# A base inverse moved to GpSimd, two copies moved to ScalarE, and a new order on TensorE

## The chip, the core and the metric

One core of one Trainium2 chip runs the kernel. The metric is device time in microseconds: 972.38 us before, the median of 3 runs (970.90 to 973.85).

## What is computed

Two layers over 16 sequences of 256 tokens with 128 features. The first attention is a linear recurrence whose state is updated token by token; it fills roughly the first half of the time and the change does not touch it. What follows it is:

```
x = layernorm(x + L0_attn(x))
x = layernorm(x + L0_ffn(x))      # gelu(x U1 V1 + b1) U2 V2 + b2
x = layernorm(x + L1_attn(x))     # gated delta rule, 2 heads of 64
x = layernorm(x + L1_ffn(x))      # a 128x128 product, by Fourier transform in the reference

# L1_attn, per token t: xp = silu(conv(x Win)); q, k normalised; a, b = mean of sigmoids
S = a * (S - b * (S k) k^T) + b * v k^T
out = S q
```

## The kernel before

The part that the change touches comes after the recurrence of the first layer. It takes the 16 sequences in 8 pairs. The delta rule of the second layer is solved in chunks of 128 tokens: for each chunk and head (8 "solves" in a pair) the inverse of a triangular 128x128 matrix is needed. It is built by a base inverse of the eight 16x16 blocks on the diagonal of each solve, all 64 blocks side by side on 64 partitions, and three merges (levels 4, 5 and 6) on TensorE.

**Four stages, four pairs at a time.** `run` calls `body` on each engine for 11 iterations (three written out, a loop of four, four written out). In one iteration pair n goes through `dense` (layernorm, feed-forward, the projection `in_mm`, the convolution), pair e = n-1 through `entry` (gates, q and k, the Gram products, the weights `ap`), pair l = n-2 through `inverse`, and pair r = n-3 through `rest` (the chunk products, the output projection and the last layernorm). `dense` is in iterations 0 to 7, `entry` in 1 to 8, `inverse` in 2 to 9, `rest` in 3 to 10.

**What sets the order.** Each engine has its own queue, written out by hand in `body`; an instruction waits on semaphores, and all behind it on that engine wait too. No planner chooses anything.

**How an inverse passes through the engines.** VectorE's `weights(0)` and `weights(1)` (L843) write `ap` from the two Gram products `gram(0)` and `gram(1)` of TensorE. When the last of them is done, SyncE sends the diagonal blocks to DRAM (L491, 8 transfers) and back into `diag` (L493), which raises `diag_in`. In the next iteration `base_inverse` makes 15 steps over j. Each step has a multiplication (L827) and a subtraction (L830), and each of the two waits for the one before it by the semaphore `base_step`; its size is (j+1)(15-j) elements on 64 partitions: 15, 28, 39, 48, 55, 60, 63, 64, and down again to 15. Between the steps VectorE does other work: after five steps the copies `rst` (L852), after eight the sum of squares and `n2m` (L858, L860) and `rhs` (L864). The last subtraction raises `dinv_ready`. SyncE then writes `dinv` to DRAM (L483) and back into `tt` as diagonal blocks (L486, 8 transfers), which raises `tt_in`. TensorE waits for it before the transposes of L1565, copies of them go to `ti`, and the levels follow: `a_times_t`, `t_times_m` and `turn_t`, with `masked` and `merged` (L813, L818) on VectorE between them. Level 6 has two copies on VectorE: L944 (`mh`, raises `m1_ready`) and L953 (the last block of `tt`, raises `ttf`), each two instructions.

**GpSimd** has in this part only the powers for the layernorms (`ln_power`, L604), the power `rn` for the norms of q and k (L611, it waits for `n2m`), and two instructions that clear `dinv` and `tt` (L625, L628).

**TensorE** ends an iteration with `in_mm`, `gram(1)`, `out_mm`, `t_times_m(6)` and the transposes for `tok4`, and begins the next with `turn` (transposes of `x_tok`), `u_chunk(0)`, the gates `ab_mm`, `hidden(0)`, `hidden(1)`, the q and k products `qk_mm`, then `r_mm`, `nr_mm` (waits for `rst`), `hidden(2)`, `hidden(3)`, `u_chunk(1)` (waits for `rhs`), `w2_mm`, the sums `a64_mm` (wait for `kqt`, which VectorE makes from `rn` at L872).

Of the kernel before, what the change touches and what calls it, by code (L numbers as in the profile page):

```python
# [16 lines left out]
ALU = mybir.AluOpType  # L17
# [4 lines left out]
P = 128  # L22
# [86 lines left out]
def layers_kernel(nc, xT, mats, consts, Wf1, Wf2, Wg, Wo1, Wo2, U1t, V1, U2t, V2, cols, out):  # L109
    ctx = ExitStack()  # L110
    with ctx:
# [390 lines left out]
        def _(pool):  # L502
# [103 lines left out]
            def body(pair, alt, live):  # L606
                (n, e, l, r), (dense, entry, inverse, rest) = pair, live
                if entry:

                    pool.wait_ge(G["n2_max"], e + 1)  # L610
                    pool.tensor_tensor(rn[:], n2m[:], halfpow[:], ALU.pow).then_inc(G["rn_ready"], 1)  # L611
                if dense:
                    ln_power(n, 1, 0)
                if rest:
                    ln_power(r, 0, 1)
                if dense and more(n):
                    ln_power(n + 1, 0, 0)
                if entry:

                    if rest:  # L620
                        pool.wait_ge(G["u_mm"], CH * (r + 1))
                    if not isinstance(e, int) or e > 0:
                        pool.wait_ge(G["tt_in"], 16 * DIAG * e)
                    ds = slice(0, DIAG * SOLVES)
                    pool.tensor_tensor(dinv.rearrange("p i j -> p (i j)").rearrange("p (a b) -> p a b", b=P),  # L625
                                       C[ds, CONST["eye0"]:CONST["eye0"] + BASE * BASE // P, :],
                                       zeros[ds, :].unsqueeze(1).to_broadcast([DIAG * SOLVES, BASE * BASE // P, P]), ALU.add)
                    pool.memset(tt[alt[1]], 0.0).then_inc(G["base_step"], 1)  # L628
                if rest:
                    ln_power(r, 1, 1)  # L630
# [4 lines left out]
        def _(v):  # L635
# [170 lines left out]
            def body(pair, alt, live):  # L806
# [13 lines left out]
                def base_inverse(js):  # L820

                    for j in js:
                        w = BASE - 1 - j
                        prod = dprod[:, 0:(j + 1) * w].rearrange("p (c t) -> p c t", t=w)
                        below = dinv[:, 0:j + 1, j + 1:BASE]
                        v.wait_ge(G["base_step"], l * (2 * BASE - 2) + 2 * j + 1)
                        v.tensor_tensor(prod, diag[:, j:j + 1, j + 1:BASE].to_broadcast([DIAG * SOLVES, j + 1, w]),  # L827
                                        dinv[:, 0:j + 1, j:j + 1].to_broadcast([DIAG * SOLVES, j + 1, w]), ALU.mult).then_inc(G["base_step"], 1)
                        v.wait_ge(G["base_step"], l * (2 * BASE - 2) + 2 * j + 2)
                        v.tensor_tensor(below, below, prod, ALU.subtract).then_inc(G["dinv_ready" if j == BASE - 2 else "base_step"], 1)  # L830

# [13 lines left out]
                if inverse:  # L845
                    v.wait_ge(G["diag_in"], 16 * (l + 1))
                    base_inverse(range(0, 5))
# [5 lines left out]
                if inverse:  # L853
                    base_inverse(range(5, 8))
# [11 lines left out]
                if inverse:  # L866
                    base_inverse(range(8, BASE - 1))
# [73 lines left out]
                if inverse:  # L941
                    for g in range(GROUPS):
                        v.wait_ge(G["m1_mm"], INV * (l + 1) - GROUPS + g + 1)
                        v.tensor_copy(mh[HALF:P, GSL[g]], bank[4 + g][HALF:P, :GS * HALF].rearrange("p (k t) -> p k t", k=GS)).then_inc(G["m1_ready"], 1)  # L944
# [5 lines left out]
                if inverse:  # L950
                    for g in range(GROUPS):
                        v.wait_ge(G["x_mm"], INV * (l + 1) - GROUPS + g + 1)
                        v.tensor_scalar(tt[pl][0:HALF, GSL[g], HALF:P], bank[4 + g][0:HALF, :GS * HALF].rearrange("p (k t) -> p k t", k=GS),  # L953
                                        -1.0, None, ALU.mult).then_inc(G["ttf"], 1)
# [11 lines left out]
        def _(a):  # L966
# [128 lines left out]
            def body(pair, alt, live):  # L1095
# [23 lines left out]
                if rest:  # L1119
                    u_out(0)  # L1120
                if entry:
                    a.wait_ge(G["ab_mm"], e + 1)
                    a.activation(sa, bank[3][:], ACT.Sigmoid, bias=col[:, BA:BA + 1])
                    a.activation(sbt, bank[2][:], ACT.Sigmoid, bias=col[:, BB:BB + 1]).then_inc(G["sab"], 1)  # L1124
                if inverse:

                    a.activation(x2s[alt[2]], x2T[alt[2]], ACT.Copy).then_inc(G["x2s_ready"], 1)
# [34 lines left out]
                if rest:  # L1162
                    a.wait_ge(ln_tr[1], r + 1)
                    a.activation(x3T, bank[7][:], ACT.Copy).then_inc(G["x3_ready"], 1)
                if dense:
                    a.wait_ge(G["in_mm"], n + 1)
                    a.activation(conv.rearrange("p a n -> p (a n)"), bank[1][:], ACT.Identity, bias=col[:, CONVB:CONVB + 1],
                                 scale=col[:, CONVW + TAPS - 1:CONVW + TAPS]).then_inc(G["conv0"], 1)
                if rest:
                    a.wait_ge(G["out_mm"], r + 1)  # L1170
                    a.activation(cell, bank[6][:], ACT.Identity, bias=col[:, B3:B3 + 1]).then_inc(G["outf_ready"], 1)
                if dense:
                    a.wait_ge(G["conv1"], (TAPS - 1) * (n + 1))
                    a.activation(sg, conv.rearrange("p a n -> p (a n)"), ACT.Sigmoid).then_inc(G["sgx"], 1)
# [3 lines left out]
        def _(pe):  # L1178
# [231 lines left out]
            def body(pair, alt, live):  # L1410
# [65 lines left out]
                if rest:  # L1476
                    pe.wait_ge(G["ttf"], GROUPS * (r + 1))
                    pe.wait_ge(G["bv_ready"], r + 1)
                    u_chunk(0)
                if entry:  # L1480

                    pe.wait_ge(G["xp_ready"], e + 1)
                    if not isinstance(e, int) or e > 0:
                        pe.wait_ge(G["ap_ready"], SOLVES // 2 * e)
                    mm(bank[3][:], Wm("WaT"), xp)
                    mm(bank[2][:], Wm("WbT"), xp).then_inc(G["ab_mm"], 1)
                if dense:
# [3 lines left out]
                if entry:  # L1491

                    pe.wait_ge(G["sab"], e + 1)
                    for a in range(TILES):
                        x = mm(bank[2 + a // 2][:, a % 2 * 2 * P:(a % 2 + 1) * 2 * P], tile(xp, a),
                               W[:, W_AT["WqT"]:W_AT["WqT"] + 2, :])
                    x.then_inc(G["qk_mm"], 1)
                if rest:
# [7 lines left out]
                    x.then_inc(G["r_mm"], 1)  # L1506

# [99 lines left out]
                if entry:  # L1607
                    pe.wait_ge(G["ap_ready"], SOLVES // 2 * e + 2)
                    gram(1)
# [3 lines left out]
                if inverse:  # L1613
                    t_times_m(6)
                if rest:
# [43 lines left out]
```

## Time and profile before

| | |
|---|---|
| median of 3 runs | 972.38 us |
| the profiled execution, its own time | 974.96 us |
| its span, first to last instruction | 973.2 us |
| TensorE busy (matmuls) | 769.3 us, 79% |
| VectorE busy | 627.3 us, 64% |
| GpSimd busy | 378.6 us, 39% |
| ScalarE busy | 321.7 us, 33% |
| mean granted clock of TensorE | 0.91 of full speed |

Read it as two halves: up to about 500 us the recurrence of the first layer, then the 11 iterations. TensorE's granted clock has two levels, 1.2 and 2.4 GHz; the mean tells how often it was at the lower one. The span is 1.8 us shorter than the execution's own time, and that execution was 2.6 us above the median.

### The profile page before, as it was taken

To read this page: it belongs to the slowest core of one execution; us is meant where nothing else is said; L and a number is where in the kernel's file an instruction comes from. 1 tells how busy PE (TensorE), PEld (TensorE's weight loads), DVE (VectorE), ACT (ScalarE), POOL (GpSimd) and SP (SyncE) were. 2 spreads that over 40 slices of the span, in tenths; PEclk is the share of its full clock that TensorE was granted. 3 is DMA by queue.
4 is the path that set the end of the run, shared out by engine and by line. 5 is a ranking of instruction groups with operands and counts; after the bars stand their busy time and mean duration, and the time that the engine had idled before them with its cause. 6 is when DMAs were issued, how large, how long until landed. Compare 5 with 4: busy or idle time off the path is not lost.

```text
span 973.2 us, 11144 instructions
## 1 busy us (share of the span) xinstructions
PE 769.3 (79%) x3758; PEld 524.6 (54%) x3758; DVE 627.3 (64%) x1556; ACT 321.7 (33%) x462; POOL 378.6 (39%) x422
## 2 busy tenths in 40 slices
PE   2687878878797988998566688988898889869484
PEld 1344444434355767777333456665657575647362
DVE  0368787877786667664523675787777777766352
ACT  1752525252534340010324243434343433312110
POOL 0367667676768888775001111111111212111000
PEclk9789999999997999999678798999999999979595
DMA  5000000000000000000000000000000101010100
GB/s 197 0 1 0 1 0 1 0 1 0 1 1 1 1 1 0 1 1 1 0 0 1 3 9 6 6 4 20 3 21 1 21 1 22 1 22 1 22 11 11
DMA packets 25220, 9.62 MB, mean 10 GB/s; under 512 B 19520, under 2 KB 24720, under 8 KB 24912
## 3 DMA queue, kind: packets, MB, share of 16 engines
q1 hardware_dynamic: 25168, 8.99, 3.7%
q8 instruction: 25, 0.41, 0.2%
q14 instruction: 27, 0.22, 0.1%
HBM read 5.83 MB, written 3.15 MB: 9 GB/s over the span
## 4 chain that ended last, share of the span: by engine, by line
PE 36%; issue 22%; DVE 20%; POOL 13%; ACT 3%; DMA 3%; SPq 2%; POOLq 0%; DVEq 0%; ACTq 0%
PE bank L1180 22%; PE bank L1306 5%; POOL Z L562 3%; PE bank L1313 3%; DVE S L732 2%; POOL Z L559 2%; DVE Z L724 2%; PE bank L1302 2%; DVE work L791 2%; POOL rn L611 1%; POOL rstdF L604 1%; SPq L491 1%; DVE work L843 1%; DMA work<-blocks 1%; DVE work L830 1%
## 5 line engine op out<-in xcount | busy, mean ns | idle before, releaser
L1180 PE MATMUL bank<-work 128*128 128x128 f32 (+4 forms) x1280 | 153.9, 294 | 52.8 <-DVE work L852 18.5
L1180 PEld LDWEIGHTS bank<-work 128*128 128x128 f32 (+2 forms) x1280 | 128.9, 181 | 93.7 <-issue 22.2
L1180 PE MATMUL bank<-work,C 128*128 128x128 f32 (+5 forms) x448 | 156.3, 460 | 19.5 <-DVE work L675 7.0
L559 POOL TENSOR_TENSOR Z<-S,work 128x576 f32<-128x576 f32 x80 | 103.0, 1287 | 50.8 <-DVE S L732 50.5
L1306 PE MATMUL bank<-Z,C 128*128 128x512 f32 x160 | 90.9, 651 | 39.8 <-POOL Z L559 39.8
L1180 PEld LDWEIGHTS bank<-work,C 128*128 128x128 f32 (+1 forms) x448 | 85.2, 204 | 67.7 <-issue 28.1
L732 DVE TENSOR_REDUCE S<-Z 128x64 f32<-128x320 f32 (+1 forms) x176 | 106.9, 608 | 13.0 <-DVE Z L728 0.5
L604 POOL TENSOR_TENSOR rstdB<-vepsB,halfpow 128x4 f32<-128x4 f32 x16 | 16.1, 1009 | 194.0 <-DVE vepsB L786 194.0
L562 POOL TENSOR_TENSOR Z<-S,work 128x320 f32<-128x320 f32 x96 | 75.5, 787 | 27.7 <-DVE S L732 27.0
L724 DVE TENSOR_TENSOR Z<-bank,work 128x512 f32<-128x512 f32 x80 | 54.9, 686 | 40.7 <-PE bank L1306 40.6
L604 POOL TENSOR_TENSOR rstdF<-vepsF,halfpow 128x4 f32<-128x4 f32 x16 | 16.9, 1055 | 156.7 <-DVE vepsF L786 156.7
L1313 PE MATMUL bank<-Z,C 128*128 128x256 f32 x192 | 63.8, 415 | 17.4 <-POOL Z L562 15.4
L1180 PE MATMUL bank<-work,w 128*128 128x512 f32 x128 | 66.4, 657 | 3.5 <-ACT work L1106 2.8
L728 DVE TENSOR_TENSOR Z<-bank,work 128x256 f32<-128x256 f32 x96 | 40.6, 423 | 43.8 <-PE bank L1313 41.8
L611 POOL TENSOR_TENSOR rn<-n2m,halfpow 128x16 f32<-128x16 f32 x8 | 23.2, 2902 | 95.8 <-DVE n2m L860 95.8
L1306 PEld LDWEIGHTS bank<-Z,C 128*128 128x128 f32 x160 | 28.9, 199 | 55.7 <-POOL Z L559 53.1
L1180 PE MATMUL bank<-W,work 128*128 128x128 f32 (+1 forms) x256 | 52.1, 328 | 1.4 <-ACT work L1124 1.4
L1302 PE MATMUL bank<-work,C 128*128 128x256 f32 x160 | 50.9, 400 | 0.1
L1180 PEld LDWEIGHTS bank<-W,work 128*128 128x128 f32 x256 | 44.3, 215 | 6.8 <-ACT work L1124 5.0
L1180 PEld LDWEIGHTS bank<-work,w 128*128 128x128 f32 x128 | 25.5, 210 | 35.1 <-issue 25.7
L1309 PEld LDWEIGHTS bank<-work,C 128*128 128x128 f32 x192 | 40.3, 212 | 6.1 <-issue 1.3
L1313 PEld LDWEIGHTS bank<-Z,C 128*128 128x128 f32 x192 | 29.8, 195 | 25.0 <-POOL Z L562 24.8
(179 smaller groups left out, 1353.4 us busy)
## 6 DMA issues: line engine op xcount, KB each, us to landing
xtb<-in_xT_dram SPq DMA_DIRECT2D x1, 2048.0 KB
out_dram<-work SPq DMA_DIRECT2D x8, 256.0 KB, 2.3
C<-in_consts_dram SPq DMA_DIRECT2D x1, 1600.0 KB
blocks<-work SPq DMA_DIRECT2D x64, 8.0 KB, 1.5
work<-blocks SPq DMA_DIRECT2D x64, 8.0 KB, 1.7
W<-in_mats_dram SPq DMA_DIRECT2D x1, 832.0 KB
work<-blocks SPq DMA_DIRECT2D x8, 64.0 KB, 2.2
blocks<-work SPq DMA_DIRECT2D x8, 64.0 KB, 2.0
```

What stands on the lines that cost most here:

```text
L559: pool.tensor_tensor(Z4[h][:], S[h][:].unsqueeze(3).to_broadcast([P, BH, D0, RANK + 1]), A4[p][:, ns, :].unsqueeze(2).to_broadcast([P, BH, ...
L562: pool.tensor_tensor(Z[h][:], S[h][:].unsqueeze(3).to_broadcast([P, BH, D0, 5]), A[p][:, k, bs, :].unsqueeze(2).to_broadcast([P, BH, D0, 5 ...
L604: pool.tensor_tensor(rstd[st][:], veps[st][:], halfpow[:, 0:TILES].unsqueeze(2), ALU.pow).then_inc(ln_pow[st], 1)
L611: pool.tensor_tensor(rn[:], n2m[:], halfpow[:], ALU.pow).then_inc(G["rn_ready"], 1)
L724: v.tensor_tensor(z[:, :, :, 0:RANK], bank[h][:].rearrange("p (b v y) -> p b v y", y=RANK, v=D0), B4[p][:, ns, :].unsqueeze(2).to_broadcas ...
L728: v.tensor_tensor(z[:, :, :, 0:4], bank[h][:, 0:4 * BH * D0].rearrange("p (b v y) -> p b v y", y=4, v=D0), B[p][:, k, BH * h:BH * h + BH, ...
L732: v.tensor_reduce(S[h][:], z[:], AX.X, ALU.add).then_inc(s_ready[h], 1)
L1180: return pe.matmul(o, w, x, start=start, stop=stop)
L1302: nc.tensor.matmul(bank[h][:].rearrange("p (n e y) -> p n e y", e=2, y=4)[:, :, :, 2:4], K("sum8"), vm4[p][:, ns, :, :].rearrange("p b v ( ...
L1306: nc.tensor.matmul(bank[h][:].rearrange("p (n y) -> p n y", y=RANK), K("sum8"), Z4[h][:, :, :, 0:RANK].rearrange("p b v y -> p (b v) y"), ...
L1309: nc.tensor.matmul(bank[h][:, 0:4 * BH * D0].rearrange("p (n y) -> p n y", y=4)[:, :, 2:4], K("sum8"), vm[p][:, k, bs, :, :].rearrange("p ...
L1313: nc.tensor.matmul(bank[h][:, 0:4 * BH * D0], K("sum8"), Z[h][:, :, :, 0:4].rearrange("p b v y -> p (b v) y"), start=False, stop=True, ski ...
```

## The change

`base_inverse` goes to GpSimd's queue, unchanged but for the engine, eight steps ahead of the power `rn` and seven behind it. The copies to `mh` and to the last block of `tt` go to ScalarE's queue, `mh` between `x3T` and the convolution's first term, the block of `tt` behind `outf`. ScalarE's `u_out(0)` goes behind the two sigmoids. On TensorE `u_chunk(0)` goes behind the gates, `qk_mm` behind `r_mm`, and `gram(1)` behind `out_mm` and `t_times_m(6)`.

```diff
@@ GpSimd, body
+                def base_inverse(js):
+                    for j in js:
+                        w = BASE - 1 - j
+                        prod = dprod[:, 0:(j + 1) * w].rearrange("p (c t) -> p c t", t=w)
+                        below = dinv[:, 0:j + 1, j + 1:BASE]
+                        pool.wait_ge(G["base_step"], l * (2 * BASE - 2) + 2 * j + 1)
+                        pool.tensor_tensor(prod, ..., ALU.mult).then_inc(G["base_step"], 1)
+                        pool.wait_ge(G["base_step"], l * (2 * BASE - 2) + 2 * j + 2)
+                        pool.tensor_tensor(below, below, prod, ALU.subtract).then_inc(...)
+                if inverse:
+                    pool.wait_ge(G["diag_in"], 16 * (l + 1))
+                    base_inverse(range(0, 8))
                 if entry:
                     pool.wait_ge(G["n2_max"], e + 1)
                     pool.tensor_tensor(rn[:], n2m[:], halfpow[:], ALU.pow).then_inc(G["rn_ready"], 1)
+                if inverse:
+                    base_inverse(range(8, BASE - 1))
@@ VectorE, body
-                def base_inverse(js): ...
-                if inverse:
-                    v.wait_ge(G["diag_in"], 16 * (l + 1))
-                    base_inverse(range(0, 5))
                 if rest:
                     (rst copies)
-                if inverse:
-                    base_inverse(range(5, 8))
                 (n2, n2m, rhs)
-                if inverse:
-                    base_inverse(range(8, BASE - 1))
...
-                (copies to mh, ahead of weights(1); copies to tt, ahead of the statistics of tok4)
@@ ScalarE, body
-                if rest:
-                    u_out(0)
                 if entry:
                     (sigmoids sa, sbt)
+                if rest:
+                    u_out(0)
...
                 if rest:
                     (x3T)
+                if inverse:
+                    for g in range(GROUPS):
+                        a.wait_ge(G["m1_mm"], INV * (l + 1) - GROUPS + g + 1)
+                        a.activation(mh[HALF:P, ...], bank[4 + g][HALF:P, ...], ACT.Copy).then_inc(G["m1_ready"], 1)
                 (conv0, outf)
+                if inverse:
+                    for g in range(GROUPS):
+                        a.wait_ge(G["x_mm"], INV * (l + 1) - GROUPS + g + 1)
+                        a.activation(tt[alt[2]][0:HALF, ..., HALF:P], bank[4 + g][0:HALF, ...],
+                                     ACT.Copy, scale=-1.0).then_inc(G["ttf"], 1)
                 (sg)
@@ TensorE, body
 turn(x_tok);  - u_chunk(0);  ab_mm;  + u_chunk(0);  hidden(0), hidden(1)
 - qk_mm;  r_mm;  + qk_mm;  nr_mm;  hidden(2), hidden(3) ...
 in_mm;  - gram(1);  out_mm;  t_times_m(6);  + gram(1);  tok4
```

## Rows read from the trace of the kernel before

**Rows 1.** TensorE in order of time: start, length, shape; then idle and its releaser
```profile
663.21 1.88 PE L1180 MATMUL bank<-work,w 128*128 128x512 f32 x4
...
712.56 3.54 PE L1180 MATMUL bank<-work,w 128*128 128x512 f32 x4
...
726.80 1.04 PE L1565 MATMUL bank<-C,work 128*128 128x128 f32 x8
728.09 2.05 PE L1180 MATMUL bank<-work 128*128 128x128 f32 x16 [0.25 <-ACT work L1149]
...
747.27 1.13 PE L1180 MATMUL bank<-work 64*128 64x256 f32 x8 [1.40 <-DVE work L843]
...
749.95 1.15 PE L1180 MATMUL bank<-work 128*64 128x64 f32 x16 [0.49 <-DVE work L944]
...
753.56 1.10 PE L1180 MATMUL bank<-work 128*128 128x64 f32 x8 [1.45 <-DVE work L953]
```

**Rows 2.** VectorE in order of time, iterations 5 and 6
```profile
709.23 0.17 DVE L827 TENSOR_TENSOR work<-work 64x15 f32<-64x15 f32 x1 [1.80 <-DMA work<-blocks]
...
718.19 0.18 DVE L830 TENSOR_TENSOR work<-work 64x15 f32<-64x15 f32 x1
...
747.13 2.30 DVE L938 SCALAR_TENSOR_TENSOR work<-bank,col,work 128x510 f32<-128x510 f32 x3
749.46 0.77 DVE L944 COPY work<-bank 64x256 f32<-64x256 f32 x2
750.26 1.29 DVE L843 TENSOR_TENSOR work<-bank,work 128x512 f32<-128x512 f32 x2
...
759.15 0.17 DVE L827 TENSOR_TENSOR work<-work 64x15 f32<-64x15 f32 x1 [1.72 <-DMA work<-blocks]
```

**Rows 3.** SyncE's queue in order of time
```profile
718.55 0.53 SPq L483 DMA_DIRECT2D blocks<-work  x1
...
751.73 3.96 SPq L491 DMA_DIRECT2D blocks<-work  x8
```

**Rows 4.** TensorE's weight loads in order of time
```profile
726.37 0.14 PEld L1565 LDWEIGHTS bank<-C,work 128*128 128x128 f32 x1 [0.24 <-DMA work<-blocks]
```

**Rows 5.** GpSimd's groups by form: count, busy us, mean ns, idle before
```profile
L611 POOL TENSOR_TENSOR rn<-n2m,halfpow 128x16 f32<-128x16 f32 x8 | 23.2, 2902 | 95.8 <-DVE n2m L860 95.8
...
L513 POOL TENSOR_TENSOR work<-work 128x512 f32<-128x512 f32 x8 | 10.2, 1279 | 0.1
...
L597 POOL TENSOR_TENSOR work<-S,work 128x64 f32<-128x64 f32 x2 | 0.6, 296 | 1.2 <-PE bank L1180 0.9 <-DVE S L732 0.3
```

**Rows 6.** GpSimd in order of time: two instructions, the second waiting for the first
```profile
335.48 0.73 POOL L534 TENSOR_TENSOR work<-work 128x256 f32<-128x256 f32 x1
336.28 0.72 POOL L536 TENSOR_TENSOR work<-work 128x256 f32<-128x256 f32 x1
```

**Rows 7.** VectorE in order of time, the base inverse of iteration 9
```profile
905.56 0.17 DVE L827 TENSOR_TENSOR work<-work 64x15 f32<-64x15 f32 x1 [1.57 <-DMA work<-blocks]
...
913.17 0.18 DVE L830 TENSOR_TENSOR work<-work 64x15 f32<-64x15 f32 x1
```

**Rows 8.** VectorE's and ScalarE's groups by form from 520 us on
```profile
L891 DVE TENSOR_TENSOR work<-work,bcol 128x512 f32<-128x512 f32 x8 | 5.5, 682 | 0.0
```
```profile
L1111 ACT ACTIVATE work<-bank 128x256 f32<-128x256 f32 x16 | 6.1, 384 | 44.5 <-PE bank L1180 44.4
```

**Rows 9.** TensorE in order of time, iteration 9
```profile
921.09 1.97 PE L1565 MATMUL bank<-C,work 128*128 128x128 f32 x8 [4.74 <-DMA work<-blocks]
922.89 2.69 PE L1180 MATMUL bank<-work 128*128 128x128 f32 x16
```

**Rows 10.** Stretches: us, busy PE, PEld, DVE, ACT, POOL; then clock, DMA
```profile
705.00:710.00 5.00, 5.00 (x22) 2.84 (x22) 2.03 (x8) 3.58 (x6) 1.01 (x1) 1.00 0.29 74
710.00:715.00 5.00, 3.26 (x15) 1.62 (x14) 4.50 (x18) 2.39 (x5) 0.14 (x1) 0.76 0.00 0
```

**Rows 11.** One line of GpSimd: shortest, median and longest of its instructions
```profile
L562 POOL TENSOR_TENSOR Z<-S,work x96: 733/744/1428, 291.2 to 447.2; 128x320 f32<-128x320 f32 x96
```

More of the change, by code:

```diff
@@ L607, in body @@
                 (n, e, l, r), (dense, entry, inverse, rest) = pair, live
+                def base_inverse(js):
[4 more added lines that the diff above has]
+                        pool.wait_ge(G["base_step"], l * (2 * BASE - 2) + 2 * j + 1)
+                        pool.tensor_tensor(prod, diag[:, j:j + 1, j + 1:BASE].to_broadcast([DIAG * SOLVES, j + 1, w]),
+                                        dinv[:, 0:j + 1, j:j + 1].to_broadcast([DIAG * SOLVES, j + 1, w]), ALU.mult).then_inc(G["base_step"], 1)
+                        pool.wait_ge(G["base_step"], l * (2 * BASE - 2) + 2 * j + 2)
+                        pool.tensor_tensor(below, below, prod, ALU.subtract).then_inc(G["dinv_ready" if j == BASE - 2 else "base_step"], 1)
+                if inverse:
+                    pool.wait_ge(G["diag_in"], 16 * (l + 1))
+                    base_inverse(range(0, 8))
                 if entry:
@@ L818, in merged @@
                         v.tensor_tensor(ti[:, GSL[g]], ti[:, GSL[g]], quad(bank[4 + g][:]), ALU.subtract).then_inc(G["ti_ready"], 1)
[L820 to L830, printed above, removed]
                 def scans(h, src):
@@ L940, in body @@
                                                ALU.mult, ALU.add).then_inc(G["conv1"], 1)
[L941 to L944, printed above, removed]
                 if entry:
@@ L949, in body @@
                     v.tensor_tensor(xp, conv.rearrange("p a n -> p (a n)"), sg, ALU.mult).then_inc(G["xp_ready"], 1)
[L950 to L954, printed above, removed]
                 if rest:
@@ L1164, in body @@
                     a.activation(x3T, bank[7][:], ACT.Copy).then_inc(G["x3_ready"], 1)
+                if inverse:
+                    for g in range(GROUPS):
+                        a.wait_ge(G["m1_mm"], INV * (l + 1) - GROUPS + g + 1)
+                        a.activation(mh[HALF:P, g * GS:(g + 1) * GS], bank[4 + g][HALF:P, :GS * HALF].rearrange("p (k t) -> p k t", k=GS),
+                                     ACT.Copy).then_inc(G["m1_ready"], 1)
                 if dense:
@@ L1171, in body @@
                     a.activation(cell, bank[6][:], ACT.Identity, bias=col[:, B3:B3 + 1]).then_inc(G["outf_ready"], 1)
+                if inverse:
+                    for g in range(GROUPS):
+                        a.wait_ge(G["x_mm"], INV * (l + 1) - GROUPS + g + 1)
+                        a.activation(tt[alt[2]][0:HALF, g * GS:(g + 1) * GS, HALF:P], bank[4 + g][0:HALF, :GS * HALF].rearrange("p (k t) -> p k t", k=GS),
+                                     ACT.Copy, scale=-1.0).then_inc(G["ttf"], 1)
                 if dense:
@@ L1475, in body @@
                     turn(n, 0, 0, x_tok, bank[1])
[L1476 to L1479, printed above, removed]
                 if entry:
@@ L1486, in body @@
                     mm(bank[2][:], Wm("WbT"), xp).then_inc(G["ab_mm"], 1)
+                if rest:
+                    pe.wait_ge(G["ttf"], GROUPS * (r + 1))
+                    pe.wait_ge(G["bv_ready"], r + 1)
+                    u_chunk(0)
                 if dense:
@@ L1490, in body @@
                     hidden(1)
[L1491 to L1497, printed above, removed]
                 if rest:
@@ L1506, in body @@
                     x.then_inc(G["r_mm"], 1)
+                if entry:
+                    pe.wait_ge(G["sab"], e + 1)
+                    for a in range(TILES):
+                        x = mm(bank[2 + a // 2][:, a % 2 * 2 * P:(a % 2 + 1) * 2 * P], tile(xp, a),
+                               W[:, W_AT["WqT"]:W_AT["WqT"] + 2, :])
+                    x.then_inc(G["qk_mm"], 1)
+                if rest:
                     pe.wait_ge(G["rst_ready"], H1 * (r + 1))
@@ L1606, in body @@
                     mm(bank[1][:], Wm("WinT"), x2T[alt[0]]).then_inc(G["in_mm"], 1)
-                if entry:
-                    pe.wait_ge(G["ap_ready"], SOLVES // 2 * e + 2)
-                    gram(1)
                 if rest:
@@ L1614, in body @@
                     t_times_m(6)
+                if entry:
+                    pe.wait_ge(G["ap_ready"], SOLVES // 2 * e + 2)
+                    gram(1)
                 if rest:
```

## The prediction, made before the change was run

> **What bounds the kernel now.** The page's shares come first: TensorE is busy for 79% of the span, but that mixes two halves. The change touches only the second, so I went to the timelines of one steady iteration on TensorE, VectorE, GpSimd and SyncE, one after the other. The list of waits on TensorE is tempting there: it shows short gaps, each released by VectorE, 1.40 us ahead of `gram(1)`, 0.49 ahead of `t_times_m(6)`, 1.45 ahead of `u_chunk(0)` [rows 1], and a gap ahead of `nr_mm`, behind `rst`. The change aims at these gaps. Whether they set the iteration is another question, and the timelines answer it: there is a ring that goes once round per iteration and leaves hardly any room.
>
> Follow it from the transposes of L1565, which start at 726.80 [rows 1]. `weights(1)` ends at 750.26 + 1.29 = 751.55 [rows 2], 24.75 later. SyncE sends the diagonal at 751.73 [rows 3], and the base inverse begins at 759.15, released by the DMA [rows 2], 7.60 later. The base inverse of the iteration before takes from 709.23 to 718.19 + 0.18 = 718.37 [rows 2], 9.14. SyncE starts at 718.55 [rows 3], and the transposes come 8.43 after 718.37. Sum: 24.75 + 7.60 + 9.14 + 8.43 = 49.92, which is the iteration: the base inverse starts at 709.23 and 759.15, 49.92 apart. Of the 8.43, the weight load ahead of the transposes was itself released by the DMA at 726.37 [rows 4], so only some 0.4 to 0.6 is room. The gaps on TensorE are inside the ring's slack, except where they delay `weights(1)`.
>
> **The change part by part.**
>
> *The base inverse on GpSimd.* GpSimd's multiplications and additions take 296 ns for 64 elements and 1279 ns for 512 [rows 5]: 2.19 ns per element above 156 ns. The 15 steps have 30 instructions and 1360 elements in all: 30 x 0.156 + 1360 x 0.00219 = 7.66 us. Each instruction waits for the one before. The one such pair in the trace leaves 336.28 - (335.48 + 0.73) = 0.07 us [rows 6]; 30 of these are 2.10. So 9.76 us, 0.325 a step. No row has an instruction so short on 64 partitions, so this is bounded. From below: as fast as VectorE, whose 30 steps take 6.8 us (in iteration 9 the whole takes 913.17 + 0.18 - 905.56 = 7.79 [rows 7], of which `rst` and `rhs` are about 1.0). From above: VectorE's 512 elements with two inputs in SBUF take 682 ns [rows 8] against 1279, a ratio of 1.88, and 6.8 x 1.88 = 12.8 us. I take 9.76, as the 64-element row is the nearest.
>
> The Trainium skill, GPSIMD Engine Reference, section Performance versus the Vector engine, speaks against this move: it calls elementwise work on two inputs about twice as slow there. The ratio of the two 512-element rows agrees; by the page's own 1.96 the base inverse would be about 13 us, an estimate.
>
> *The power `rn` in the middle of it.* It takes 2.90 us [rows 5] plus one wait, 2.97. Before it ran on GpSimd while VectorE went on with the inverse; now it stands in the same queue, and the last seven steps, with SyncE's nine transfers behind them, wait for it. `n2m` should be there in time: `qk_mm` ends some 32 us into the ring, the sum of squares some 35, and GpSimd reaches `rn` at about 37. So from `diag_in` to `dinv_ready` it is 9.76 + 2.97 = 12.73 us in the seven inverses that have `rn` and 9.76 in the last: 98.9. Before, the eight stretches were 8.16, 10.17, five of 9.13 and 7.79 [rows 2, 7], together 71.8. That is **+27.1 us**, and all of it lies on the ring. Also queued behind GpSimd's wait for `diag_in` is the power for `dense`; its statistics come some 46 us into the ring, and GpSimd is free at 44, so nothing waits there.
>
> *A port in common.* GpSimd's 320-element product takes 733 ns at best and 1428 at worst [rows 11], while VectorE works beside it. Around the new base inverse VectorE has one operation with two SBUF inputs, L891, 0.68 us [rows 8]. The bounds are 0 and 0.7 us an iteration, 5.6 in all; I take 0, since VectorE is mostly waiting then. The Trainium skill, SBUF — State Buffer, section SBUF: two separate sides, says that such an operation and GpSimd lock each other out for a whole instruction; the spread of the 320-element row agrees, and the sum by it would lie near the upper bound if each L891 met a step.
>
> *The copies and `gram(1)`.* ScalarE's copy of 256 elements takes 0.384 us [rows 8]; it fits where ScalarE is idle. Queued behind the `mh` copies is the convolution's first term, which waits for `in_mm` anyway; behind the copies to `tt` is the sigmoid, which waits for the convolution. `in_mm` ends at 747.27 - 1.40 = 745.87 [rows 1]. Then come `out_mm` (1.1), `t_times_m(6)` (1.15) and `gram(1)` (1.13), which ends at about 749.25. The convolution on VectorE ends at 747.13 + 2.30 = 749.43 [rows 2], and `weights(1)` follows at once, since L944 with its 0.8 us no longer stands between. So `weights(1)` ends 0.8 us earlier. This holds in six passes (iterations 2 to 7): -4.8. In iteration 8 there is no convolution, and `gram(1)` comes behind 2.2 us of other work: `weights(1)` ends 1.9 us later. Together **-2.9 us**. If the cover failed (a copy late by 0.5 us), it would cost those 0.5 us per pass.
>
> *Room used up.* From `dinv_ready` to the transposes the eight passes show 7.37, 7.82, 7.83, 8.43, 7.82, 8.46, 11.24 and 7.74. With the ring longer, TensorE stands waiting each time, and the transfers' own 7.8 are left: -0.6, -0.65 and -3.4, **-4.7 us**.
>
> *The other moves.* `u_chunk(0)`, `qk_mm` and `rst` now run without a wait, and TensorE gains some 3 us up to `hidden(3)`. Two waits come in their place: about 1.3 us ahead of the gates (the product `xp`, 24.7 into the ring) and about 1.4 ahead of `a64_mm`, since `kqt` needs `rn`. TensorE then reaches the transposes at about 47.7. The transfers land at 23.95 + 7.6 + 12.73 + 7.8 = 52.1. What is gained turns into a wait of about 4.4 us for `tt_in`; these edits count nothing.
>
> *The clock.* Iteration 9 shows such a wait: 4.74 us idle, then the eight transposes take 1.97 us and the next sixteen products 2.69 [rows 9], against 1.04 and 2.05 at full clock [rows 1], 1.57 lost. Shorter gaps do it too: the stretch from 710 us has 0.76 of the clock after 1.00 [rows 10], and its four products took 3.54 us, where those of the iteration before took 1.88 [rows 1]. TensorE is without a gap from the transposes to `in_mm`, so a slow start there moves `weights(1)`. Seven new waits (iterations 2 to 8; iteration 9 had it) at 1.57: **+11.0 us**; the bounds are 0 and 11.6 (1.66 each, by the four products).
>
> Sum: 27.1 - 2.9 - 4.7 + 11.0 = +30.5 us. The profiled execution was 974.96, so the changed one would be 1005.5; the median lies 2.6 below it, so 972.4 + 30.5 = **1003 us**.
>
> **The rivals.**
>
> *GpSimd is quick enough (faster).* If a step took as little as on VectorE, the ring would close sooner. The point from which it decides: 30.5 us over 8 x 30 instructions are 0.127 each, so below 0.325 - 0.127 = 0.198 us a step the kernel is faster. At 0.17, the length of VectorE's shortest step, it would be 972.4 + 30.5 - 240 x 0.155 = 966, and without the waits the clock would stay up: about 955 to 960. For it speaks only that no row has these shapes; against it, the 296 ns row alone is above 0.198. 5%.
>
> *No clock loss.* The new wait might meet a clock that stays up: a gap of 1.45 us [rows 1] was followed by products at full clock. Then 972.4 + 19.5 = 992. Against it, the gap is three times as long. 20%.
>
> *GpSimd at VectorE's ratio.* A base inverse of 12.8 us adds 8 x 3.0 = 24 us: 1027. The 512-element rows speak for it, the 64-element row against. 12%.
>
> *No difference.* If the transfers' wait were hidden by something that I have missed, the gaps saved and the time added might cancel: 972. The ring leaves no room for it. 3%.
>
> **How the numbers follow.** The forecast has 60% and its own range is 996 to 1013. The range of 8 in 10 reaches to the case without clock loss, with a step cheaper by 0.02 us (-5), and upward most of the way to the ratio: 986 to 1024. What a measurement of this kernel can tell from no change is about 0.3%, 3 us. Faster 5%, same 3%, slower 92%.
>
> **What the changed profile would show.** GpSimd's steps of 0.22 to 0.37 us from start to start, 12 to 13 us from the first to the last with `rn` inside; iterations of about 53 to 54 us; a wait of 3 to 5 us for the DMA ahead of L1565, with a lower clock behind it; no gaps ahead of `t_times_m(6)`, `u_chunk(0)` and `nr_mm`; `weights(1)` right behind the convolution. The prediction is wrong if the steps are below 0.2 us, or if the transposes start without a wait.

## The result and the profile after

The changed kernel takes 999.66 us, the median of 4 runs (998.85 to 1000.47). The kernel before took 972.48 beside it. The ratio is 1.0274, with a 95% interval of 1.0253 to 1.0294: slower by 27 us. The profiled execution took 1000.47, its span is 998.7. The ratios here and below leave out one execution that was far slower than the others of its kernel, 986.31 us in the first kernel with the inverse cut in two.

First the place that the prediction calls the ring. TensorE in order of time, one pass from `nr_mm` to the gates of the next iteration (it answers to [rows 1, 9]; columns as there):

```profile
723.10 1.10 PE L1180 MATMUL bank<-work 128*128 128x64 f32 x8 [1.06 <-DVE work L865]
...
729.33 0.70 PE L1180 MATMUL bank<-work,C 128*128 128x256 f32 x2 [1.65 <-DVE work L871]
...
740.02 1.97 PE L1566 MATMUL bank<-C,work 128*128 128x128 f32 x8 [4.04 <-DMA work<-blocks]
741.82 3.78 PE L1180 MATMUL bank<-work 128*128 128x128 f32 x16
...
767.05 1.13 PE L1180 MATMUL bank<-work,W 128*128 128x512 f32 x2 [1.06 <-DVE work L944]
```

TensorE now waits 4.04 us for the DMA ahead of the transposes, and they and the next sixteen products take 1.97 + 3.78 us where [rows 1] have 1.04 + 2.05: near the lower of the clock's two levels. The gaps ahead of `gram(1)`, `t_times_m(6)` and `u_chunk(0)` are gone. Short ones stand ahead of the gates (for `xp`), `u_chunk(1)` (for `rhs`) and `a64_mm` (for `kqt`).

GpSimd in order of time, one base inverse (it answers to VectorE's in [rows 2]):

```profile
719.65 0.21 POOL L616 TENSOR_TENSOR work<-work 64x15 f32<-64x15 f32 x1 [4.29 <-DMA work<-blocks]
719.94 0.21 POOL L619 TENSOR_TENSOR work<-work 64x15 f32<-64x15 f32 x1
...
724.78 0.31 POOL L619 TENSOR_TENSOR work<-work 64x64 f32<-64x64 f32 x1
725.06 2.89 POOL L627 TENSOR_TENSOR rn<-n2m,halfpow 128x16 f32<-128x16 f32 x1
727.93 0.30 POOL L616 TENSOR_TENSOR work<-work 64x63 f32<-64x63 f32 x1
...
732.42 0.22 POOL L619 TENSOR_TENSOR work<-work 64x15 f32<-64x15 f32 x1
```

From 719.65 to 732.64 it is 12.99 us, with `rn` in the middle and no idle time ahead of it; before it was 9.14. VectorE around `weights(1)` (it answers to [rows 2]):

```profile
762.90 2.30 DVE L937 SCALAR_TENSOR_TENSOR work<-bank,col,work 128x510 f32<-128x510 f32 x3
765.12 1.28 DVE L849 TENSOR_TENSOR work<-bank,work 128x512 f32<-128x512 f32 x2
```

`weights(1)` follows the convolution at once. Next, TensorE's waits over the second half, summed by what ended them (us in total, times, longest). Before:

```profile
PE bank L1180 <- DVE work L852: 18.5, 8, 6.5
PE bank L1180 <- DVE work L953: 7.3, 6, 1.5
PE bank L1180 <- DVE work L843: 7.2, 6, 1.4
...
PE bank L1565 <- DMA work<-blocks: 4.7, 1, 4.7
```

After:

```profile
PE bank L1566 <- DMA work<-blocks: 33.6, 8, 12.1
PE bank L1180 <- DVE work L871: 16.5, 6, 5.2
PE bank L1180 <- DVE work L865: 8.7, 8, 2.6
```

The waits that the change aimed at (L852 is `rst`, L953 the block of `tt`, L843 `weights`) have shrunk. The largest part of TensorE's idle time is at the DMA now, 33.6 us, and 25 us are at `kqt` and `rhs` (L871, L865). Last, stretches from one start of the transposes to the next, with the sum over the seven passes (columns as in [rows 10]). Before, then after:

```profile
676.84:726.80 49.96, 44.55 (x296) 32.48 (x294) 38.48 (x131) 19.50 (x31) 8.63 (x7) 0.97 0.06 12
726.80:776.10 49.30, 43.00 (x295) 31.79 (x294) 38.52 (x131) 19.51 (x31) 8.66 (x7) 1.00 0.06 11
...
sum 343.65, PE 287.93 PEld 214.54 DVE 246.57 ACT 116.99 POOL 52.32; mean PE 41.13 PEld 30.65 DVE 35.22 ACT 16.71 POOL 7.47
```

```profile
686.85:740.02 53.17, 44.85 (x294) 33.24 (x295) 32.33 (x99) 20.92 (x35) 16.53 (x37) 0.96 0.06 10
740.02:794.05 54.03, 46.05 (x295) 34.45 (x295) 31.46 (x96) 21.03 (x35) 16.55 (x37) 0.94 0.05 10
...
sum 365.41, PE 295.79 PEld 223.94 DVE 192.86 ACT 127.34 POOL 106.69; mean PE 42.26 PEld 31.99 DVE 27.55 ACT 18.19 POOL 15.24
```

The seven passes are 21.8 us longer. TensorE does the same products in them and is busy 7.9 us longer: that is the clock. VectorE loses 53.7 us of work, and it buys nothing.

By the prediction's terms, up to the last start of the transposes (921.09 before, 946.21 after, 25.1 later; the first `diag_in` itself comes 1.3 us earlier):

| part of the ring, us | before | after | difference | predicted |
|---|---|---|---|---|
| base inverse, eight | 71.8 | 101.3 | +29.5 | +27.1 |
| `dinv_ready` to the transposes, eight | 66.7 | 57.8 | -8.9 | -4.7 |
| transposes to SyncE's send behind `weights(1)`, seven | 168.3 | 174.4 | +6.1 | -2.9 + 11.0 = +8.1 |
| `weights(1)` to `diag_in`, and the first `diag_in` | | | -1.6 | 0 |

### The profile page after: what moved, and what is told of

It reads as the page before. It is cut to its first block, busy times and chain, and to the rows that moved or that the text cites. A ratio compares the mean times of both kernels' runs of the same rounds, so it can differ in the third digit from the quotient of the medians.

```text
span 998.7 us, 11148 instructions
## 1 busy us (share of the span) xinstructions
PE 777.4 (78%) x3758; PEld 534.2 (53%) x3758; DVE 569.8 (57%) x1284; ACT 333.5 (33%) x494; POOL 441.4 (44%) x662
## 4 chain that ended last, share of the span: by engine, by line
PE 32%; issue 19%; POOL 18%; DVE 18%; DMA 5%; SPq 4%; ACT 3%; POOLq 1%; DVEq 0%; ACTq 0%
PE bank L1180 19%; PE bank L1306 5%; POOL Z L562 3%; PE bank L1313 3%; POOL work L619 3%; POOL work L616 3%; SPq L491 2%; DMA work<-blocks 2%; DVE S L750 2%; POOL Z L559 2%; DVE work L809 2%; DVE Z L742 2%; DMA blocks<-work 2%; PE bank L1302 2%; DVE work L937 2%
## 5 line engine op out<-in xcount | busy, mean ns | idle before, releaser
L1180 PE MATMUL bank<-work 128*128 128x128 f32 (+4 forms) x1280 | 158.1, 299 | 22.7 <-DVE work L865 8.7
L1180 PEld LDWEIGHTS bank<-work 128*128 128x128 f32 (+2 forms) x1280 | 136.2, 188 | 62.3 <-issue 31.7
L1306 PE MATMUL bank<-Z,C 128*128 128x512 f32 x160 | 88.3, 634 | 39.9 <-POOL Z L559 39.9
L562 POOL TENSOR_TENSOR Z<-S,work 128x320 f32<-128x320 f32 x96 | 75.5, 787 | 27.9 <-DVE S L750 27.2
L1180 PE MATMUL bank<-work,w 128*128 128x512 f32 x128 | 61.7, 616 | 3.2 <-ACT work L1096 2.6
L616 POOL TENSOR_TENSOR work<-work 64x15 f32<-64x15 f32 (+7 forms) x120 | 31.4, 262 | 58.9 <-DMA work<-blocks 50.7
L831 DVE TENSOR_TENSOR work<-bank,C 128x512 f32<-128x512 f32 x32 | 22.1, 691 | 60.2 <-PE bank L1180 60.2
L1180 PE MATMUL bank<-W,work 128*128 128x128 f32 (+1 forms) x256 | 54.8, 341 | 0.0
```

The source lines that it names most:

```text
L562: pool.tensor_tensor(Z[h][:], S[h][:].unsqueeze(3).to_broadcast([P, BH, D0, 5]), A[p][:, k, bs, :].unsqueeze(2).to_broadcast([P, BH, D0, 5 ...
L616: pool.tensor_tensor(prod, diag[:, j:j + 1, j + 1:BASE].to_broadcast([DIAG * SOLVES, j + 1, w]), dinv[:, 0:j + 1, j:j + 1].to_broadcast([D ...
L1180: return pe.matmul(o, w, x, start=start, stop=stop)
L1306: nc.tensor.matmul(bank[h][:].rearrange("p (n y) -> p n y", y=RANK), K("sum8"), Z4[h][:, :, :, 0:RANK].rearrange("p b v y -> p (b v) y"), ...
```

## The experiments

The theory on trial: the ring sets the time; it got longer by the base inverse on GpSimd with `rn` inside it, and the clock behind TensorE's new wait added to that. The rivals: the other moves matter, or the clock does not.

**One part alone (two kernels).** The first is the changed kernel with the inverse back on VectorE in its old three pieces, the second the kernel before with only the inverse moved.

```diff
 VectorE, in the changed kernel
+                if inverse:
+                    v.wait_ge(G["diag_in"], 16 * (l + 1))
+                    base_inverse(range(0, 5))
                 (rst)
+                (base_inverse(range(5, 8)))
                 (n2, n2m, rhs)
+                (base_inverse(range(8, BASE - 1)))
 GpSimd
-                (both pieces of base_inverse)
```

> The changed kernel with the base inverse back on VectorE, where it stood before; the copies on ScalarE and TensorE's new order stay. Ring theory: the changed kernel is slow because the base inverse on GpSimd, with the power rn inside it, lies on the ring from weights(1) over the base inverse to the transposes; without it the ring is about 23.9 + 7.6 + 9.1 + 7.2 to 7.8 = 48 to 48.5 us, so 958 to 968 us, faster than before. Rival, the new order on TensorE and the copies on ScalarE cost the time: 990 us or more. Rival, they do nothing either way: 972 us.

> The kernel before with only the base inverse moved to GpSimd; copies and order as before. Ring theory: the base inverse adds 29.5 us in eight passes, the room used up gives back some 9, the clock takes some 9, and the 0.8 us per pass that weights(1) gained is not there: 998 to 1008 us. Rival, the new order is to blame: 972 to 980 us.

Measured: the inverse alone takes 1003.51 us, ratio 1.0327 (1.0291 to 1.0363). All else without it takes 970.58, ratio 0.9971 (0.9955 to 0.9987). Against the 973.04 of the same batch these are +30.5 and -2.5; together +28.0, about the whole change's +27.2. In the inverse alone, TensorE's wait is there as in the changed kernel:

```profile
741.14 1.57 PE L1563 MATMUL bank<-C,work 128*128 128x128 f32 x8 [4.13 <-DMA work<-blocks]
```

So the loss is the inverse's, as predicted. But the other parts gained 2.5 us where 4 to 14 were expected. In order of time, TensorE of the first kernel shows a longer wait for `rst`:

```profile
711.04 1.22 PE L1182 MATMUL bank<-work 128*128 128x128 f32 x4 [3.86 <-DVE work L853]
712.05 3.62 PE L1182 MATMUL bank<-work,w 128*128 128x512 f32 x4
```

L853 is `rst`, and it stands on VectorE behind five steps that wait for `diag_in`. TensorE comes earlier and waits longer, at one place, and the four products behind it take 3.62 us instead of 1.88. That closes a second ring: `diag_in` 708.26, `nr_mm` 2.78 later, the transposes at 726.76 another 15.72 later, SyncE's send behind `weights(1)` at 750.76 and the next `diag_in` at 758.10: 49.84 us, about a pass of the kernel before (49.92). A gap saved on TensorE ahead of `rst` turns into a longer wait for `rst`.

**The length of the inverse (two kernels).** The power computed twice, or replaced by a product with zeros (which leaves the norms of q and k out and makes q and k zero).

```diff
 GpSimd, the first
                     pool.wait_ge(G["n2_max"], e + 1)
+                    pool.tensor_tensor(rn_twice[:], n2m[:], halfpow[:], ALU.pow)
                     pool.tensor_tensor(rn[:], n2m[:], halfpow[:], ALU.pow).then_inc(G["rn_ready"], 1)
 GpSimd, the second
-                    pool.tensor_tensor(rn[:], n2m[:], halfpow[:], ALU.pow).then_inc(G["rn_ready"], 1)
+                    pool.tensor_tensor(rn[:], n2m[:], zeros[:, 0:2 * SOLVES], ALU.mult).then_inc(G["rn_ready"], 1)
```

> The changed kernel with the power rn computed twice, the first time into a tile that nobody reads. Ring theory: 2.9 us more between the eighth and the ninth step of seven base inverses, so 7 x 2.9 = 20 us more: 1017 to 1024 us. Rival, what stands in GpSimd's queue is hidden behind TensorE's own work: 1000 us, within 3.

> The changed kernel with the power rn replaced by a product with zeros on GpSimd, so q and k are not normalised but zero: this part of the computation is left out. The instruction takes some 0.2 us in place of 2.9. Ring theory: 2.7 us less in seven base inverses, 19 us: 979 to 985 us. Rival, the power is hidden: 1000 us, within 3.

Measured: 1017.48 us, ratio 1.0453 (1.0427 to 1.0479), and 980.27, ratio 1.0085 (1.0063 to 1.0107). Against the kernel before beside them (973.04 and 971.88) these are +44.4 and +8.4, where the change alone has +27.2. A second power adds 7 x 2.92 = 20.4 us to the inverses and 17.2 to the time. The missing one takes 13.0 - 10.31 = 2.69 from each of seven inverses, 18.8, and 18.8 from the time. GpSimd in order of time, of the first kernel and of the second:

```profile
735.75 2.90 POOL L628 TENSOR_TENSOR rn_twice<-n2m,halfpow 128x16 f32<-128x16 f32 x1
738.61 2.90 POOL L629 TENSOR_TENSOR rn<-n2m,halfpow 128x16 f32<-128x16 f32 x1
```

```profile
712.75 0.22 POOL L627 TENSOR_TENSOR rn<-n2m,zeros 128x16 f32<-128x16 f32 x1
```

What stands between `diag_in` and `dinv_ready` comes out of the time nearly one to one. In the first kernel that is a sum of opposite terms: `kqt` needs `rn`, so TensorE's long waits move to `kqt` (36.7 us in seven waits, against 16.5 in six in the changed kernel), the way from `dinv_ready` to the transposes grows from 57.8 to 61.1 us, and in most passes the clock is up behind the transposes, so that from there to SyncE's send the seven passes take 166.6 us instead of 174.4. In the second these terms hardly change. The power in the inverse's midst is worth 19 us, two thirds of the loss.

**The clock.** Three products without use, ahead of the wait for `tt_in`, keep TensorE busy for most of the wait.

```diff
+                    for _ in range(3):
+                        mm(bank[4][:], K("ident"), C[:, 0:4, :])
                     pe.wait_ge(G["tt_in"], 16 * DIAG * (l + 1))
```

> The changed kernel with three extra products of 512 columns on TensorE (about 2.6 us at full clock, results overwritten by the transposes) ahead of the wait for tt_in. The wait there is 1.0 to 4.2 us in seven passes, so they cost little by themselves. If the lower clock behind the wait has the 9 us that I work out from the trace: 990 to 996 us. If the clock's part is not on the ring: 999 to 1004 us.

Measured: 997.09 us, ratio 1.0237 (1.0209 to 1.0265), 3.1 below the changed kernel's place. That difference is little above the noise, since the changed kernel's interval begins at 1.0253; what it consists of is read from the traces. TensorE in order of time:

```profile
733.91 2.74 PE L1180 MATMUL bank<-C 128*128 128x512 f32 x6
736.49 1.04 PE L1568 MATMUL bank<-C,work 128*128 128x128 f32 x8
737.78 2.05 PE L1180 MATMUL bank<-work 128*128 128x128 f32 x16 [0.25 <-ACT work L1139]
```

The transposes and the sixteen products are back at full clock. From the transposes to SyncE's send behind `weights(1)` the seven passes sum to 167.0 us against 174.4: 7.4 come back. Not all of it reaches the end: in some passes the fill itself holds the transposes (`dinv_ready` to the transposes 8.97 and 9.07 instead of 7.2; 61.5 in all instead of 57.8), and the way from the send to `diag_in` is 1.9 us longer in all, which stays unexplained. The clock is a cost of its own, and the time falls between the two expectations because the cure costs as well.

**The place of `gram(1)`.** The changed kernel with `gram(1)` ahead of `out_mm` and `t_times_m(6)` again.

```diff
 in_mm
+                (gram(1))
 out_mm;  t_times_m(6)
-                (gram(1))
```

> The changed kernel with gram(1) back ahead of out_mm and t_times_m(6) on TensorE. In iterations 2 to 7 weights(1) follows the convolution anyway, so nothing changes there; in iteration 8 gram(1) comes 2 us earlier: 997 to 1000 us. Rival, the place of gram(1) matters in every pass (it waits for weights(0) and holds out_mm and t_times_m(6) behind it, and so tok4 and the next iteration): 1003 us or more.

Measured: 1001.99 us, ratio 1.0323 (1.0294 to 1.0353); +30.1 against the kernel before beside it, 2.9 above the change. That lies between the two. The eight inverses sum to 107.3 us instead of 101.3, and GpSimd in order of time shows the reason:

```profile
617.69 2.90 POOL L627 TENSOR_TENSOR rn<-n2m,halfpow 128x16 f32<-128x16 f32 x1 [2.17 <-DVE n2m L861]
```

`rn` waits 2.17 us for `n2m`, and seven steps wait behind it. TensorE comes to `qk_mm` later, since it waits 2.47 us for `xp` ahead of the gates where the changed kernel waits 1.14, and with it comes the norm. The old order as such is not the reason. The kernel with the inverse alone has the whole old order, and there `rn` never waits:

```profile
L626 POOL TENSOR_TENSOR rn<-n2m,halfpow 128x16 f32<-128x16 f32 x7 | 20.3, 2895 | 0.0
```

There each of the seven inverses takes 13.0 us. So beside the other moves the late `gram(1)` keeps GpSimd from waiting, a wait that the kernel before's order does not have either, and it gains nothing by itself.

**The inverse on VectorE behind TensorE's products (three kernels).** The second ring asks for VectorE to give `rst` and `rhs` first. All three are the changed kernel with the inverse on VectorE:

```diff
 1: rst | steps 0-7 | n2, n2m, rhs | steps 8-14 | kqt
 2: rst | steps 0-1 | rhs, n2, n2m | steps 2-14 | kqt
 3: rst | steps 0-1 | rhs, n2, n2m | steps 2-8  | kqt | steps 9-14
```

> The changed kernel with the base inverse on VectorE, but behind the copies rst instead of five steps ahead of them: rst then needs no diagonal from the DMA. With the inverse on VectorE in its old place, TensorE waited up to 8.7 us for rst. Second-ring theory (the diagonal held back rst, and rst held back TensorE): the wait for rst goes, the ring is 24.0 + 7.5 + 8.5 + 7.3 to 7.8 = 47.3 to 47.8 us, TensorE's own way 47.9, so some 2 us per iteration less than before: 955 to 964 us. Rival, TensorE's own work is the bound: 968 to 972 us, as with the inverse in its old place.

> The changed kernel with the base inverse back on VectorE, rst ahead of it, rhs after its second step and the norm right behind rhs, the other thirteen steps after that, kqt last. Theory (the ring sets the time, and the new order on TensorE costs only where a product that VectorE owes TensorE stands behind the inverse in VectorE's queue): TensorE no longer waits for rst or rhs, a pass is 24.0 + 7.2 + 8.9 + 7.5 = 47.6 us, 956 to 968, the upper end if a wait of about 3.5 us ahead of a64 (for kqt) pulls the clock down. Rival (no order with the inverse on VectorE gains, as some wait always takes the place of the last one): 970 to 978.

> As the run before, but kqt stands ahead of the last six steps of the inverse. Theory: the wait ahead of a64 is gone (or below 1 us), the base inverse is 1.3 us longer (about 10.1) and TensorE waits some 3 us for the transfers: 966 to 976, later than the run before by 1.3 us a pass. Rival (the wait ahead of a64 and its clock are what costs): faster than the run before, 950 to 960.

Measured: 975.70 (1.0038; 1.0024 to 1.0052), 984.19 (1.0108; 1.0075 to 1.0140) and 975.56 (1.0018; 0.9998 to 1.0037). None gains; the third can't be told from the kernel before. TensorE in order of time, one pass of each:

```profile
713.63 1.96 PE L1180 MATMUL bank<-work 128*128 128x64 f32 x8 [4.43 <-DVE work L863]
715.39 5.08 PE L1180 MATMUL bank<-work,w 128*128 128x512 f32 x8
```

```profile
716.14 1.10 PE L1180 MATMUL bank<-work 128*128 128x64 f32 x8 [0.15 <-DVE work L857]
...
724.62 1.22 PE L1180 MATMUL bank<-work,C 128*128 128x256 f32 x2 [3.90 <-DVE work L871]
```

```profile
719.79 0.70 PE L1182 MATMUL bank<-work,C 128*128 128x256 f32 x2 [1.16 <-DVE work L871]
...
729.71 1.10 PE L1568 MATMUL bank<-C,work 128*128 128x128 f32 x8 [1.86 <-DMA work<-blocks]
```

The wait moves from `rst` to `rhs` (L863), then to `kqt` (L871), then it is cut in pieces. The theory's times are missed by the first two, and both are later even than their rivals said (972 and 978 at most). With 3.90 us of idle time in one place the clock falls: from `a64_mm` to the transposes it is 733.69 - 724.62 = 9.07 us, where the changed kernel needs 6.65 (729.33 to its end of work at 735.98). The third stands at the upper end of its expected time, but it is faster than the second and not later, as the rival had it, though by far less than the rival said. Shorter waits did not save its clock: behind 1.86 us ahead of the transposes it falls, and from there to SyncE's send it is 25.7 us, in three of the passes, against 24.0 in the one that keeps the clock. The expectations priced the wait and put too little on the clock behind it.

**The copies alone.** The kernel before with the two copies on ScalarE and `gram(1)` behind `t_times_m(6)`, nothing else.

```diff
 VectorE:  - (mh copies ahead of weights(1));  - (copies to tt)
 ScalarE:  + (mh copies ahead of conv0);  + (copies to tt behind outf)
 TensorE:  in_mm;  - gram(1);  out_mm;  t_times_m(6);  + gram(1)
```

> The kernel before with only two edits: the last merge's two copies on ScalarE, and gram(1) behind t_times_m(6). The base inverse stays on VectorE in its old three pieces, and TensorE's order at the start of an iteration stays. Theory (the ring sets the time; weights(1) is the only point of it that these edits touch): weights(1) ends 0.8 us earlier in six passes, the room of some 0.5 us ahead of the transposes may take or give a part of it: 963 to 969. Rival (VectorE's later work, or the wait for rst in the old order, takes the place of the gap saved): 971 to 975.

Measured: 971.07 us, ratio 0.9982 (0.9966 to 0.9998), a gain of 1.4 us by the medians and of 0.2 to 3.3 by the interval; the rival's 971. `weights(1)` is earlier (transposes to SyncE's send behind it 163.7 against 168.3 over seven passes), and TensorE waits for `rst` (L852) at one place:

```profile
714.48 1.22 PE L1181 MATMUL bank<-work 128*128 128x128 f32 x4 [4.61 <-DVE work L852]
```

This profile is of the slowest of its twelve executions, 977.62, and it is late before the part that the edits touch: the first `diag_in` comes at 567.84 against 561.91. From there its seven passes are 3.9 us shorter than the kernel before's, so how much of this reaches the end of a usual execution stays open.

**The inverse cut in two (two kernels).** Its first steps on GpSimd, the rest on VectorE ahead of `kqt`, so that nothing on VectorE stands behind the DMA and `rn` runs beside the steps. Cut after eight; and after six with `rhs` ahead of the sum of squares.

```diff
 GpSimd:   base_inverse(range(0, 8)); rn; - base_inverse(range(8, BASE - 1))
 VectorE:  rst; n2, n2m; rhs; + base_inverse(range(8, BASE - 1)); kqt
```

> The changed kernel with the inverse cut in two: its first eight steps stay on GpSimd, ahead of the power rn; its last seven go to VectorE, behind rhs and ahead of kqt. So nothing on VectorE stands behind the wait for the DMA, and rn runs beside the steps again. Theory (the 13.0 us on GpSimd with rn in their midst are the loss, and the queue behind diag_in is what a VectorE inverse costs): the base inverse takes 5.4 on GpSimd and 3.2 on VectorE, 8.7 in all, TensorE reaches the transposes about when the transfers land, a pass is some 48.5 us, the clock stays up: 955 to 966, faster than both kernels. Rival (the hand-over or kqt, now 0.5 us later, makes a new wait as in the three runs with the inverse on VectorE): 970 to 980.

> As the run before, but cut after six steps, and rhs ahead of the sum of squares on VectorE. Theory: rn starts about 1 us earlier, the inverse and kqt end some 0.5 us earlier, the wait of 1.0 us ahead of u_chunk(1) goes: 950 to 963, 2 to 6 below the run before. Rival as there: no difference to it.

Measured: 976.54 (1.0019; 0.9998 to 1.0040) and 975.80 (1.0035; 1.0017 to 1.0053): both in the first rival's 970 to 980, and no difference between them, as the second rival had it. The executions of the first lie between 969.79 and 986.31, its profiled one took 970.57, so its profile shows one of its better executions. Stretches by pass of the first, then of the second:

```profile
625.85:677.62 51.77, 45.84 (x295) 34.31 (x294) 34.00 (x110) 20.93 (x35) 12.88 (x23) 0.93 0.06 11
677.62:725.26 47.64, 43.08 (x295) 31.77 (x294) 33.90 (x110) 20.92 (x35) 12.85 (x23) 1.00 0.06 12
```

```profile
676.74:727.27 50.53, 46.25 (x296) 34.34 (x294) 34.77 (x114) 20.93 (x35) 11.69 (x19) 0.93 0.06 11
```

Three of the first kernel's passes take 47.6 to 47.9 us, less than the 48.5 of the theory and than any full pass before, at a clock of 1.00. The pass at 0.93 has the same work and takes 51.77, and in the second kernel most are of that kind. TensorE in order of time, the first kernel and the second:

```profile
712.27 1.10 PE L1192 MATMUL bank<-work 128*128 128x64 f32 x8 [1.07 <-DVE work L875]
...
718.77 0.70 PE L1192 MATMUL bank<-work,C 128*128 128x256 f32 x2 [1.91 <-DVE work L883]
```

```profile
717.49 1.09 PE L1192 MATMUL bank<-work,C 128*128 128x256 f32 x2 [2.69 <-DVE work L883]
```

Waits of 1.07 and 1.91 us (1.01 and 2.24 in the next pass) left the clock up. One of 2.69 did not, nor did 1.10 and 3.29 in the first kernel's pass of 51.77. That two short waits are safer than one is not shown by this. With the inverse back on VectorE one pass has a wait of 2.51 us, with one of 0.86 behind it, and keeps the clock at 1.00:

```profile
809.55 0.71 PE L1182 MATMUL bank<-work 128*128 128x128 f32 x4 [2.51 <-DVE work L853]
```

```profile
775.69:823.71 48.02, 43.14 (x296) 31.57 (x294) 36.90 (x127) 19.44 (x33) 8.63 (x7) 1.00 0.06 12
```

In the kernel before, a wait of 1.74 us ahead of `nr_mm` was enough for it to fall (the stretch from 710 in [rows 10]), and one of 1.66 in the next pass was not. Removing the wait for `rhs` only brought TensorE to the next wait earlier. The inverse's length was right (8.70 us). The expected time was missed, since only some passes kept the clock. Why some passes keep it and others do not stays open, and with it whether this parts the executions of the first kernel, of which one was traced.

## Why the prediction was right, and where its terms were off

*The ring and its sign.* Shown: the inverse alone gives the loss, and its length comes out of the time nearly one to one. The forecast's own range of 996 to 1013 holds the 999.66. That 1003 came so near is in part luck: the inverse was put 2.4 us too low, while the other three rows of the table were put 4.2, 2.0 and 1.6 too high, and these errors partly cancel.

*The base inverse: +27.1 predicted, +29.5 measured.* The step is right, the size low by 2.4. By form, GpSimd after and VectorE before:

```profile
L616 POOL TENSOR_TENSOR work<-work 64x15 f32<-64x15 f32 x16 | 3.4, 211 | 51.3 <-DMA work<-blocks 50.7
L619 POOL TENSOR_TENSOR work<-work 64x64 f32<-64x64 f32 x8 | 2.5, 313 | 0.6
```

```profile
L827 DVE TENSOR_TENSOR work<-work 64x15 f32<-64x15 f32 x16 | 2.7, 171 | 24.5 <-DMA work<-blocks 24.2
L830 DVE TENSOR_TENSOR work<-work 64x64 f32<-64x64 f32 x8 | 1.7, 217 | 0.3
```

The fifteen steps with `rn` take 13.0 us, 2.9 of it the power: 10.1 for 30 instructions, 0.34 each from start to start, against 0.325 predicted. The rival "at VectorE's ratio" falls: instruction for instruction the ratio is 1.23 to 1.44 by the lines above, not 1.88. The Trainium skill, GPSIMD Engine Reference, section Performance versus the Vector engine, calls elementwise work on two inputs about twice as slow there; that does not hold for instructions this short. The rival "GpSimd is quick enough" falls too: it needed 0.198 a step, and the shortest instruction alone has 0.211.

*The port in common: 0 predicted.* GpSimd's subtraction and VectorE's product with two SBUF inputs (shortest, median and longest), then one of these products in order of time:

```profile
L619 POOL TENSOR_TENSOR work<-work x120: 209/279/315, 560.9 to 939.1; 64x15 f32<-64x15 f32 x16, 64x28 f32<-64x28 f32 x16, 64x39 f32<-64x39 f32 x16, 64x48 f32<-64x48 f32 x16
...
L890 DVE TENSOR_TENSOR work<-work,bcol x8: 681/682/731, 534.9 to 894.4; 128x512 f32<-128x512 f32 x8
```

```profile
732.46 0.73 DVE L890 TENSOR_TENSOR work<-work,bcol 128x512 f32<-128x512 f32 x1
```

No step of GpSimd is longer than its size asks for. L890 met the inverse's last step in three of eight passes, here the one at 732.42 above, and took 0.69, 0.73 and 0.73 us in them against 0.68 in the other five. So the 0 was right in size, far from the bound of 0.7 a pass; that the two met so rarely was luck.

*Room used up: -4.7 predicted, -8.9 measured.* The failed assumption is that 7.8 us of the way from `dinv_ready` to the transposes were the transfers' own, although the prediction's own list of eight has a 7.37. With TensorE standing ready, the eight ways take 6.92 to 7.39. So 0.6 us more of each pass before was room.

*`weights(1)`: -2.9 predicted.* The first kernel above has these edits with the clock up behind the transposes: 164.4 us over the seven passes against 168.3, so -3.8.

*The clock: +11.0 predicted.* The changed kernel's 174.35 less these 164.43 is +9.9, of which the fill got 7.4 back. The rival "no clock loss" is out. The total was right within a tenth, while the price per wait was not one price: pass by pass it is 1.2, 1.9, 1.6, 2.5, 1.2 and 1.4, and next to nothing in the seventh, behind the shortest wait, 1.0 us.

*Edits counted at nothing.* The wait for `tt_in` took what they saved, 2.2 to 4.2 us in six passes (4.4 predicted). The waits ahead of `a64_mm` were 1.65 to 3.2 in four passes with a convolution (1.4 predicted) and 5.2 in the one without, and one of 1.0 ahead of `u_chunk(1)`, for `rhs`, was not foreseen. Missed was what `gram(1)` does for `n2m` beside the other moves: in its old place among them `rn` waits, at 2.9 us.

*What the prediction did not see* is that the kernel before has two rings of nearly one length, the second by `rst` and VectorE's queue behind `diag_in`. It did not bear on this change, but with the clock it fits that no order tried beat the kernel before by more than about 0.3%.

## What to carry to other kernels

Before work is moved off a busy engine, look for the chain that closes on itself from iteration to iteration: the busy share of an engine says nothing there, and a dependent chain of short instructions belongs to the engine with the shortest start-to-start time, with nothing long in its midst. When one ring is shortened, ask what wait TensorE meets next, and read from the trace whether the clock falls behind it: here waits of 1.7 to 2.5 us did either.

## What the runs showed of the hardware that was not expected

GpSimd's power of 16 elements on 128 partitions takes 2.90 us, its product of the same shape 0.22: thirteen times less. A chain of dependent GpSimd instructions of 15 to 64 elements runs at 0.29 to 0.39 us from start to start, VectorE's at 0.20 to 0.26. And a handover of the chain from GpSimd to VectorE in the middle of it cost next to nothing: in the kernel cut after eight steps GpSimd's last step began at 713.96 and lasted 0.31, and VectorE's next began at 714.31.
